# Second attention setup: zeroing moved ahead, masked adds for K and V, reload summed in parts on GpSimd, attention's opening placed among B's products

### What does this kernel compute?

```python
def xattn1(x, y, Wq, bq, Wk, bk, Wv, bv, Wo, bo):      # N_HEADS, D_HEAD = 8, 32
    q, k, v = x @ Wq.T + bq, y @ Wk.T + bk, y @ Wv.T + bv
    q, k, v = (split_heads(a) for a in (q, k, v))
    scores = jnp.einsum('bhqd,bhkd->bhqk', q, k) / math.sqrt(D_HEAD)
    o = jnp.einsum('bhqk,bhkd->bhqd', softmax(scores), v)
    return merge_heads(o) @ Wo.T + bo

for xattn, ffn in ((xattn0, ffn0), (xattn1, ffn1)):     # the layers
    x = x + xattn(layernorm(x), ctx)
    x = x + ffn(layernorm(x))
```

### What does the change do?

- Before the second-last routed tile's scatter, GpSimd zeroes `row`, V's block-diagonal tile and sets `head0`; the memory for them is taken outside the setup. While single tiles are scattered, even and odd ones go to different arrays, and a scatter waits for the one before the last.
- K's and V's block diagonals are written by two `scalar_tensor_tensor` on VectorE for each group, (product + bias) x head mask, on all 128 partitions; K's needs no zeroed tile. The 8 small ScalarE copies are gone.
- A's products come in pairs: one eviction for 128 x 616 in place of two for 128 x 308.
- The reload has five parts (2, 2, 4, 4, 4 tiles); GpSimd adds the arrays, a part at a time; VectorE only takes statistics. The deviation is made for tiles 0 to 3, and then for the other 12.
- Attention's first steps (tiles 0 and 1, the transpose of tile 2) stand among B's products; the second deviation, with two loads of an activation table on ScalarE, comes behind them and ahead of tile 1's exponentials.
- The products on zeros in the setup (14) and in attention's first steps (4 and 2) are gone.

The diff, in which the lines taken out of `second_setup` and context lines are left out; the former stand in full in the kernel above:

```diff
class SplitDeviation:
...
-    def __init__(self, nc, g, sem, tag):
-        self.nc, self.g, self.first = nc, g, NT - 4
+    def __init__(self, nc, g, sem, tag, first=NT - 4):
+        self.nc, self.g, self.first = nc, g, first
...
     def part(self, i, a):
...
     return Stage(sync, tensor, gpsimd, vector, scalar, (s_blo, len(b_items)))
...
-def second_setup(nc, ctx, g, L, sem, before, early, after):
+def second_setup(nc, ctx, g, L, sem, before, early, after, opening):
...
+    deviation = SplitDeviation(nc, g, sem, T + "ln", before.FIRST)
...
+    ps = ctx.enter_context(nc.psum_tensor(T + "ps", [P, 8, 512], FP))
+    ps_k = lambda gi: ps[:, gi, 0:JB]
+    ps_v = lambda gi: ps[:, G + gi, 0:JB]
+    ps_u = lambda r: ps[0:1, 4 + r, 0:n]
+    ps_a = lambda a: ps[:, 0:2, 0:n] if a % 2 else ps[:, 6:8, 0:n]
+    ps_b = lambda i: ps[:, 5 + i % 2, :].rearrange("p (a d) -> p a d", d=D)
...
+    a_items = [(gi, b) for gi in range(G) for b in range(NB)]
     b_items = [(b, c0, min(2, L.chunks - c0)) for b in range(NB) for c0 in range(0, L.chunks, 2)]
...
     def tensor(pe):
         stage_over(pe, after)
         pe.wait_ge(early.s_w, 16)
...
+        for weights, loaded, out in ((wk, early.s_wk, ps_k), (wv, early.s_wv, ps_v)):
+            pe.wait_ge(loaded, 32)
+            for gi in range(G):
                 for k in range(CK):
...
+                    last = nc.tensor.matmul(out(gi), weights[:, k, gi * P:(gi + 1) * P], c[:, k], start=k == 0, stop=k == CK - 1)
+                last.then_inc(s_kv, 1)
         pe.wait_ge(early.s_wq, 64)
...
+        for a, (gi, b) in enumerate(a_items):
+            if b == 0:
                 pe.wait_ge(s_bk, gi + 1)
                 for r in range(NB):
                     wait(pe, s_ul, gi * NB + r - 1)
...
+                    nc.tensor.matmul(ps_u(r), bq[:, gi:gi + 1], kbd[:, gi, r, :], start=True, stop=True).then_inc(s_u, 1)
             wait(pe, s_alo, a - 1)
...
+            if a == 1:
+                pe.wait_ge(s_bk, G)
+            for k in range(DK):
+                last = nc.tensor.matmul(ps_a(a)[:, k], wq[:, gi, k * P:(k + 1) * P], kbd[:, gi, b, :], start=True, stop=True)
+            last.then_inc(s_a, 1)
         pe.wait_ge(s_bv, G)
...
+        pe.wait_ge(s_ul, G * NB)
+        pe.wait_ge(s_alo, len(a_items))
         for i, (b, c0, nch) in enumerate(b_items):
             wait(pe, s_blo, i - 1)
             for ch in range(c0, c0 + nch):
                 over = [gi for gi in range(G) if gi * n < (ch + 1) * P and (gi + 1) * n > ch * P]
                 for gi in over:
                     v0 = base[gi] + (ch - L.c0[gi]) * P
...
+                    last = nc.tensor.matmul(ps_b(i)[:, ch - c0, :], vbd[:, b, v0:v0 + P], wo[:, gi, :],
                                             start=gi == over[0], stop=ch > 0 and gi == over[-1])
                 if ch == 0:
...
+                    last = nc.tensor.matmul(ps_b(i)[:, 0, :], head0[:], bo[:], start=False, stop=True)
             last.then_inc(s_b, 1)
-        warm(nc, g, ps_u[:, 0, 0:D], 14)
...
+            opening.tensor(pe, i)
...
     def vector(dve):
         stage_over(dve, after)
...
+        v.tensor_reduce(mask[:], g.ident[:].rearrange("p (h d) -> p h d", d=dh), AX.X, ALU.add).then_inc(s_mask, 1)
+        dve.wait_ge(s_mask, 1)
+        heads = mask[:].rearrange("p (h j) -> p h j", j=1).to_broadcast([P, hp, KEYS])
+
+        def diagonal(dst, src, bias):
+            for b in range(NB):
+                spread = src[:, b * KEYS:(b + 1) * KEYS].rearrange("p (h j) -> p h j", h=1).to_broadcast([P, hp, KEYS])
+                last = v.scalar_tensor_tensor(out=dst[:, b].rearrange("p (h j) -> p h j", j=KEYS), in0=spread, scalar=bias,
+                                              in1=heads, op0=ALU.add, op1=ALU.mult)
+            return last
+
+        dve.wait_ge(early.s_wk, 32)
         for gi in range(G):
             dve.wait_ge(s_kv, gi + 1)
...
+            diagonal(kbd[:, gi], ps_k(gi), bk[:, gi:gi + 1]).then_inc(s_bk, 1)
+        dve.wait_ge(early.s_wv, 32)
+        dve.wait_ge(early.s_blank, early.BLANKS)
+        for gi in range(G):
+            dve.wait_ge(s_kv, G + gi + 1)
+            diagonal(vbd[:, :, off[gi]:off[gi] + n], ps_v(gi), bv[:, gi:gi + 1]).then_inc(s_bv, 1)
+        for a, (gi, b) in enumerate(a_items):
+            if b == 0:
                 for r in range(NB):
                     dve.wait_ge(s_uh, gi * NB + r + 1)
...
+                    v.tensor_tensor(g.row[LOW:SPLIT, r, keys(gi)], ps_u(r), g.row[0:1, r, keys(gi)], ALU.subtract).then_inc(s_ul, 1)
             dve.wait_ge(s_ahi, a + 1)
...
+            v.tensor_tensor(g.Al[L.n][:, b, :, keys(gi)], ps_a(a), g.Ah[L.n][:, b, :, keys(gi)], ALU.subtract).then_inc(s_alo, 1)
+        before.statistics(dve, 0, before.FIRST)
+        before.aggregate(dve, 0, before.FIRST)
+        deviation.begin(dve, 0)
+        deviation.finish(dve, 0)
+        opening.vector(dve, -1)
         for i, (b, c0, nch) in enumerate(b_items):
...
             dve.wait_ge(s_bhi, i + 1)
...
+            v.tensor_tensor(g.Bl[L.n][:, b, c0:c0 + nch, :], ps_b(i)[:, 0:nch, :], g.Bh[L.n][:, b, c0:c0 + nch, :], ALU.subtract).then_inc(s_blo, 1)
+            opening.vector(dve, i)
+            if i < 4:
+                t = before.FIRST + 2 * i
+                before.statistics(dve, t, t + 2)
+        before.statistics(dve, before.FIRST + 8, NT)
+        before.aggregate(dve, before.FIRST, NT)
+        deviation.begin(dve, 1)
+        deviation.finish(dve, 1)
...
     def scalar(act):
         stage_over(act, after)
...
+        a_.preload_act_table(ACT.Sqrt)
+        act.wait_ge(early.s_blank, early.BLANKS)
+        for a, (gi, b) in enumerate(a_items):
+            if b == 0:
                 for r in range(NB):
                     act.wait_ge(s_u, gi * NB + r + 1)
...
+                    a_.copy(g.row[0:1, r, keys(gi)], ps_u(r)).then_inc(s_uh, 1)
             act.wait_ge(s_a, a + 1)
...
+            a_.copy(g.Ah[L.n][:, b, :, keys(gi)], ps_a(a)).then_inc(s_ahi, 1)
+        deviation.act(act, 0)
+        opening.scalar(act, -1)
         for i, (b, c0, nch) in enumerate(b_items):
             act.wait_ge(s_b, i + 1)
...
+            a_.copy(g.Bh[L.n][:, b, c0:c0 + nch, :], ps_b(i)[:, 0:nch, :]).then_inc(s_bhi, 1)
+            opening.scalar(act, i)
+        a_.preload_act_table(ACT.Sqrt)
+        deviation.act(act, 1)
+        a_.preload_act_table(ACT.Exp)
+
+    return Stage(before.sync, tensor, before.gpsimd, vector, scalar, (s_blo, len(b_items)))
...
 def attention(nc, ctx, g, L, sem, after, deviation, opening):
...
     def tensor_opening(pe, i):
...
+        if L.by_head:
+            if i == 1:
+                transpose_x(0, 0)
+            if i == 2:
+                transpose_x(1, 1)
+                scores(0, 0, 0)
+            if i == 3:
+                scores(1, 1, 0)
+            if i == 5:
+                transpose_x(2, 0)
+            return
...
                 if not static or t + 2 < NT:
...
-                if static and t <= 0:
-                    warm(nc, g, ps_o[:, 0:D], 4 if t == 0 else 2)
                 if not static or t >= 1:
                     wait(pe, s_res, t - 1)
...
-        if opening:
-            evacuated, n = after.evacuated
-            pe.wait_ge(evacuated, n - 1)
-            transpose_probs(0, 0)
-        else:
-            stage_over(pe, after)
-            pe.wait_ge(s_pad, 1)
-            transpose_x(0, 0)
-            steps(pe, make(0, 0), [(-1, 1)])
+        evacuated, n = after.evacuated
+        pe.wait_ge(evacuated, n if L.by_head else n - 1)
+        transpose_probs(0, 0)
...
     def vector_opening(dve, i):
...
+        if L.by_head:
+            if i == -1:
+                pad()
+                normalise(0, 0)
+                normalise(1, 1)
+            if i == 1:
+                low_x(0, 0)
+            if i == 2:
+                low_x(1, 1)
+                normalise(2, 0)
+                shift(0, 0)
+            if i == 3:
+                total(0, 0)
+                shift(1, 1)
+            return
...
-        if opening:
-            low_x(2, 0)
-            normalise(3, 1)
-            total(1, 1)
-            low_probs(0)
-        else:
-            stage_over(dve, after)
-            pad()
-            normalise(0, 0)
-            normalise(1, 1)
-            low_x(0, 0)
-            steps(dve, step, [(-1, 1)])
+        low_x(2, 0)
+        normalise(3, 1)
+        total(1, 1)
+        low_probs(0)
...
     def scalar_opening(act, i):
...
+        if L.by_head:
+            if i == -1:
+                nc.scalar.preload_act_table(ACT.Exp)
+            if i == 1:
+                high_x(0, 0)
+            if i == 2:
+                high_x(1, 1)
+                exponentials(0, 0)
+            if i == 5:
+                high_x(2, 0)
+            return
...
             if not static or 0 <= t < NT:
...
-        if opening:
-            exponentials(1, 1)
-            high_probs(0)
-        else:
```

(117 more changed lines are left out.)

45 lines of the change are left out of this document (2 added, 43 removed).

### What does the profiler show before the change?

How to read it: one execution, slowest core, us unless ns; L and a number is a source line. 1 busy time by engine, 2 the same in 40 slices (tenths; PEclk the granted TensorE clock), 3 DMA queues, 4 the chain that set the end, 5 groups by cost and what they waited for, 6 DMA issues and landing times. The chain is left out here.

```text
span 887.7 us, 17837 instructions
## 1 busy us (share of the span) xinstructions
PE 822.5 (93%) x6095; PEld 762.0 (86%) x6095; DVE 667.5 (75%) x1359; ACT 483.7 (54%) x1021; POOL 251.0 (28%) x211
## 2 busy tenths in 40 slices
PE   8999999996979999999999999977899779999977
PEld 6888999996679999999999999955888746989877
DVE  4887999996783458888888879948688768766647
ACT  3653333322555567777777768643455542646543
POOL 8411232231015520233433322220122201523430
PEclk9999999998989999999999999989999997999999
DMA  8990000000303257677767778633000041533334
GB/s 299 291 298 21 1 0 1 0 1 10 145 21 136 96 183 270 236 237 236 233 229 218 209 227 254 179 85 123 1 1 1 1 179 54 167 105 105 114 94 163
DMA packets 60067, 115.93 MB, mean 131 GB/s; under 512 B 8482, under 2 KB 45956, under 8 KB 53220
## 3 DMA queue, kind: packets, MB, share of 16 engines
q1 hardware_dynamic: 48420, 97.48, 33.3%
q0 software_dynamic: 9408, 15.53, 7.3%
q10 hardware_dynamic: 2176, 2.10, 0.7%
HBM read 84.29 MB, written 30.79 MB: 130 GB/s over the span
## 5 line engine op out<-in xcount | busy, mean ns | idle before, releaser
L143 PE MATMUL e_ps_h<-e_xh,e_w1h 128*128 128x256 f32 (+1 forms) x496 | 141.6, 286 | 5.6 <-issue 5.6
L144 PE MATMUL e_ps_h<-e_xl,e_w1h 128*128 128x256 f32 (+1 forms) x496 | 139.2, 281 | 0.0
L145 PE MATMUL e_ps_h<-e_xh,e_w1l 128*128 128x256 f32 (+1 forms) x496 | 138.8, 280 | 0.0
L2134 POOL DMA_INDIRECT accumulated<-m_yo,m_token x39 | 77.9, 1997 | 194.2 <-ACT m_yo L2274 164.8
L143 PE MATMUL e_ps_o<-e_w2h,e_hh 128*128 128x256 f32 x440 | 122.3, 278 | 0.0
L145 PE MATMUL e_ps_o<-e_w2h,e_hl 128*128 128x256 f32 x440 | 121.8, 277 | 0.0
L144 PE MATMUL e_ps_o<-e_w2l,e_hh 128*128 128x256 f32 x440 | 121.8, 277 | 0.0
L2254 ACT ACTIVATE e_hf<-e_ps_h,e_b1s 128x256 f32<-128x256 f32 (+1 forms) x248 | 98.1, 447 | 42.1 <-PE e_ps_h L145 41.8
L1030 POOL TENSOR_TENSOR at_pr<-at_pr,at_inv 128x1168 f32<-128x1168 f32 (+2 forms) x48 | 58.6, 1234 | 212.7 <-DVE at_inv L877 212.7
L143 PEld LDWEIGHTS e_ps_h<-e_xh,e_w1h 128*128 128x128 f32 x496 | 94.8, 191 | 5.9 <-issue 5.9
L144 PEld LDWEIGHTS e_ps_h<-e_xl,e_w1h 128*128 128x128 f32 x496 | 94.9, 191 | 0.0
(11 more groups left out here) (428 smaller groups left out, 2314.7 us busy)
## 6 DMA issues: line engine op xcount, KB each, us to landing
e_w1s<-in_m_w SPq DMA_DIRECT2D x24, 1024.0 KB, 4.9
e_w2s<-in_m_w SPq DMA_DIRECT2D x24, 1024.0 KB, 6.9
slots_in<-zero SPq DMA_DIRECT2D x20, 258.0 KB, 9.5
e_xin<-slots_in SPq DMA_DIRECT2D x16, 258.0 KB
last_slots_in<-zero SPq DMA_DIRECT2D x14, 258.0 KB, 8.4
d_xin<-last_slots_in SPq DMA_DIRECT2D x10, 258.0 KB, 2.8
d_results<-last_results SPq DMA_DIRECT2D x10, 256.0 KB, 5.5
as_wk<-in_a_wk SPq DMA_DIRECT2D x2, 1024.0 KB, 9.1
```

The source lines that it names most:

```text
L143: nc.tensor.matmul(out, lh, rh, start=start, stop=False)
L144: nc.tensor.matmul(out, lh, rl, start=False, stop=False)
L145: return nc.tensor.matmul(out, ll, rh, start=False, stop=stop)
L2134: nc.gpsimd.indirect_dma_start(out=g.acc[a], out_offset=bass.IndirectOffsetOnAxis(ap=token[:, n, a:a + 1], axis=0), in_=yo[:, q, a, :], in ...
```

### How long did it take before?

| | |
|---|---|
| time, median of 3 runs | 891.41 us (887.4 to 892.5) |
| profiled execution, own time | 889.59 us |
| its span | 887.7 us |
| TensorE busy | 822.5 us (93%) |
| VectorE busy | 667.5 us (75%) |
| ScalarE busy | 483.7 us (54%) |
| GpSimd busy | 251.0 us (28%) |
| granted TensorE clock, mean | 0.968 of full speed |

### What was predicted before the run?

The prediction took a chain of short dependent steps, not an engine, to bound the kernel where the change acts. Attention starting 20 us earlier, less about 9 us given back, nets 11 us: 880.5 us, from 875 to 887.

### What happened to the run time?

Faster: a run takes 1.0% less time than it did.

The changed kernel takes 880.38 us (median of 8 runs, 877.85 to 885.82), the kernel before in the same comparison 891.13 us (8 runs, 884.89 to 893.63): a ratio of 0.9898, 95% interval 0.9867 to 0.9929, 10.75 us less. The profiled execution of after is its slowest, 885.82 us with a span of 883.9 us, so stages are compared and not spans.

A forecast was written before the change was run, and what follows sets the result against it.

The forecast's parts named there:

- No engine bounds the kernel there, a chain does: Around attention's start after the setup: no engine limits the time, a chain of short dependent steps does; 19.0 us from A's end to first transpose.
- A ends 6 us earlier: End of A's products in the setup: at 597 instead of 602.86, through early zeroing, no row wait and halved round trips.
- The zeroing takes some 5 us, so the reload gains about 0.5 us: GpSimd ahead of the second-last scatter: zeroing of some 5 us delays that scatter, so the reload starts only about 0.5 us earlier.
- Tile 0's transpose comes 20 us earlier: Attention's start: four tiles landed, summed and normalised at about 601.5, some 20 us ahead of the first transpose at 621.88.
- About 9 us are given back, above all since tile 1's exponentials come behind the second deviation: Attention's opening: statistics, B's evictions and the second deviation between its steps, with tile 1's 2.7 us exponentials behind, cost about 9 us.
- Net 11 us, 880.5 us: Whole kernel: 20 us won less 9 us given back, 11 us net, the rest as before; 0.88 chance of over 0.5% faster.
- Slower if TensorE is granted 1.2 GHz for the first four or five steps: First attention steps, without warming products: a low TensorE clock costs at least 14 us more, about 894 us; chance of slower 0.02.

### Why was the prediction right, and which terms were off?

The main cause: the kernel went from 891.13 to 880.38 us since attention's first steps of layer 1 got under way earlier. The stretch from the second setup's first product to the multiplication of tile 3's probabilities fell from 60.05 to 50.93 us, by 9.1 us; the remaining steps are nearly alike. Two parts made it, each about half. With only the zeroing moved ahead and the last scatters overlapped, the kernel before came down to 886.56 us and this stretch to 55.74 us (4.3 us). With everything but attention's opening among B's products it was 55.38 us, so the masked adds, the paired evictions of A, the sums on GpSimd and the products on zeros left out added only 0.4 us together. With the opening put among B's products it is 50.93 us (4.4 us). This split holds for this order of the steps. With the opening in its new place the others weigh more: the reload issued 4.0 us later then costs 4.9 us at tile 3, and the adds put back on VectorE 1.9 to 2.4 us.

- "No engine bounds the kernel there, a chain does." Half right. In the 17.9 us up to A's end VectorE was busy 9.9 us, and a chain did decide. In the 19.0 us from there to attention's first transpose VectorE was busy 17.9 us, so it bounded the kernel before, and the prediction's own rows (6.6 us of adds, 6.8 of statistics, B's subtractions) said so. Yet taking the adds off it shortened nothing by itself: with all of the change but the opening's place VectorE was busy 12.8 us there, and the 19.0 us became 20.3, with waits for GpSimd's sums and for B's products, and a granted TensorE clock of 0.70 of full, not 0.91.
- "A ends 6 us earlier." It ends 7.2 us earlier (10.7 us into the stretch, before 17.9). The terms that the forecast lists add up to 9.2 us and not to the 12 us that it took; VectorE's instructions in them measured 8.7 us, with 2.0 us of waits around them. The forecast also missed the clock. Before, TensorE stood idle for 3.06 us since ScalarE waited 2.2 us for the zeroed row, and behind it the granted clock was 0.50 of full for 5 us; without the wait it stayed at 1.00, and with the zeroing alone A ended 4.8 us earlier. The paired evictions brought 1.8 us more.
- "The zeroing takes some 5 us, so the reload gains about 0.5 us." The wrong size. The four zeroing instructions overlap and take 3.3 us from the first's start to the next scatter, which they hold 1.6 us, and the last scatter no longer waits 3.07 us for the one before it; the reload was issued 3.1 us earlier in the stretch. It matters: with the scatters one after another again, the reload went 4.0 us later and the kernel took 886.27 us.
- "Tile 0's transpose comes 20 us earlier." 19.3 us. Errors cancelled here, which is luck: the reload and A were earlier than forecast, but VectorE was held up. A step of the deviation lasted 2.04 us, usual 0.17, and tile 1's normalisation some 2 us longer than usual, each until GpSimd's sum beside it ended (604.21 and 607.48 us in the trace). The forecast had no such term. With the sums held back until the normalisation both were at their usual length, and the transpose came 1.7 us earlier.
- "About 9 us are given back, above all since tile 1's exponentials come behind the second deviation." 10.2 us, of which 3.9 by tile 0, 5.5 between tiles 0 and 1 and 0.7 by tile 3. The mechanism holds for tile 1: with that deviation moved behind its exponentials it came 4.5 us earlier. At tile 3 only 0.9 us of that were left, or 3.0 us counted from the first transpose. The exponentials themselves take 1.83 us, not 2.7: the eight start closer together than their mean length of 0.341 us. What the sum left out was TensorE's clock, 0.73 of full from 30 to 40 us; with 16 products on zeros in the waits it was 1.00, and tile 3 came 2.6 us earlier.
- "Net 11 us, 880.5 us." 9.1 us in the stretch, 10.75 us by the medians. The 1.6 us between are within what a median here can tell: the same kernel measured 880.38 and, in another comparison, 881.50 us, with single runs 8 us apart. That the forecast is met to 0.1 us is luck; that it is met to 2 us is the sum, with errors that cancelled.
- "Slower if TensorE is granted 1.2 GHz for the first four or five steps." It was granted 1.2 GHz for a part of them: a score product took 0.46 us in the first half of tile 0's and in tile 2's, and 0.30 us in tile 1's and 3's. That cost some 2.6 us, not 14.

How VectorE was held agrees with the Trainium skill, "SBUF — State Buffer", section "Who interferes with whom": a VectorE instruction with two inputs in SBUF contends with a GpSimd instruction that reads SBUF, so does one in a two-port mode, which tensor_scalar can enter, and the second to start waits until the first is done. The blocked ones here are products of two SBUF tiles and tensor_scalar instructions (whether in such a mode, the trace doesn't show), and a subtraction with one input in PSUM ran its usual 0.67 us beside a sum. That GpSimd's sum is the cause here is shown by the version that held the sums back, and by the one without sums on GpSimd: in both the long instructions were gone.

What stays open: the median with the sums on VectorE rose by 5.2 us while its stretch rose by 2.4, and its 10 runs (877.68 to 889.16 us) don't say whether the rest is real. No run separates what the masked adds and the 14 products on zeros left out of the setup did to the 20.3 us between A's end and the first transpose.

### What carries over to other kernels?

Read for each stretch of a stage whether an engine is full or a chain of waits decides; here it changed within 37 us. Where a chain decides, count the clock with its waits: a 2.2 us wait for a zeroed tile cost 4.8 us, since TensorE's next products ran slower. When later work is put between the steps of earlier work, order each engine's list by what is needed next: here the opening needed four of sixteen tiles, and the statistics of the other twelve still stood ahead of some of its steps. Taking work off a full engine brings little while the next step still stands behind the same queue: with the adds off VectorE but the opening in its old place, the way from A's end to the first transpose took 20.3 us and not 19.0. And when work goes from VectorE to GpSimd "beside it", see what VectorE runs at that time; the moved sums gained about 2 us as placed and 2.1 us more when they were kept away from the deviation.

### What did the runs show of the hardware that was not expected?

- Three 128x4 instructions of 0.16 to 0.17 us each, with GpSimd adding tile after tile beside them, took 0.57, 0.65 and 0.64 us: VectorE gets in between two sums, does one instruction, and waits out the next sum. Here cutting GpSimd's work finer shortened the single wait, and the first transpose still came no earlier (18.20 us into the stretch, 17.67 with the long sums).
- Statistics (one input, in SBUF) took 0.74 us for two tiles beside a running sum and 0.75 without one.
- Four zeroing instructions on GpSimd with durations of 1.73, 1.98, 0.66 and 0.56 us, 4.9 us in all, took 3.3 us from the first's start to the next instruction's: the durations of these rows don't add up, the spacing of their starts does.
- A score product of 308 columns took 0.46 us while the granted clock was 0.50 of full and 0.30 us at full clock. The clock fell in the second of two idle times of TensorE, 2.4 and 3.5 us long with 0.8 us of products between them, and in the kernel before in a single idle time of 3.06 us.
